# Patch embedding and second feed-forward product in 16-bit parts, attention applied through four array quarters, and engine orders written out

### Which function is being tuned?

```python
t = xp @ w_patch + b_patch                          # (16*64, 768) @ (768, 192)
q, k, v = split(layernorm(t) @ w_qkv)               # 12 heads of 64
attn = softmax(q @ k.T * 64 ** -0.5)
t = (attn @ v) @ w_out + b_out + t
g = gelu(layernorm(t) @ w_ff1 + b_ff1)              # 768 wide
h = g @ w_ff2 + b_ff2 + t                           # (768, 192)
# second attention on layernorm(h): 12 heads of 16, heads mixed by W_l before and by
# W_w after the softmax, then attn + lamb * (3 (attn - I) @ attn + attn), @ v, @ W_proj
h = h + that
xi = clip(round(layernorm(h) / 0.02), -128, 127)    # int8
h = h + (xi @ weight_t) * 0.0002 + bias
```

### What was edited?

- From tile 1 on, the patch embedding is three 16-bit products. ScalarE makes the high part of `x`, GpSimd the rest; the patch weights are split once.
- The second feed-forward product is three 16-bit products, with the same split of the GELU output.
- `attend` places its 64x64 products so that four in a row use four different quarters of the array; before, consecutive products used two. The output weight's rows are permuted to match, and one semaphore replaces two.
- The per-cycle lists of all engines are written out for all tiles, in new orders, and the dummy matmuls inside the cycles are gone; those ahead of the first cycle stay.

```diff
             def patch(t, done, prev):
-                pe.wait_ge(S["x_loaded"][t % 2], 16 * (t // 2 + 1))
...
+                if t == 0:
...
+                else:
+                    if t == 1:
+                        pe.wait_ge(wp_split, 1)
+                    pe.wait_ge(S["x_lo_ready"], t)
+                    for a in range(BLOCKS):
+                        last = product(bank(a1_psum, 0, DIM), x_hi[:, a, :], x_lo[:, a, :], wp_hi[:, a, :], wp_lo[:, a, :], a == 0, a == BLOCKS - 1)

-            def attend(t, done, prev, j):
+            def attend(t, done, prev):
...
+                for k in range(HB):
                     for i in range(TILE_IMAGES):
...
+                        for a in (2 * k, 2 * k + 1):
+                            for hd in range(2):
+                                rows, down = slice(hd * TOKENS, (hd + 1) * TOKENS), (hd + a) % 2 * DH
+                                last = fp32_product(a2_psum[down:down + DH, hd, place], v_f1[rows, i, a, :], pt_f[rows, a, toks])

             def mlp_down(t, done, prev):
...
-                pe.wait_ge(S["gelu_ready"][0], done)
-                pe.wait_ge(S["gelu_ready"][1], done)
+                pe.wait_ge(S["gl_lo_ready"], done)
                 for a in range(BLOCKS):
-                    last = fp32_product(bank(a2_psum, 0, DIM), gl[:, a, :], w2_f[:, a, :], a == 0, a == BLOCKS - 1)
+                    last = product(bank(a2_psum, 0, DIM), gl_hi[:, a, :], gl_lo[:, a, :], w2_hi[:, a, :], w2_lo[:, a, :], a == 0, a == BLOCKS - 1)

 # ScalarE
+            def x_split(t, done, prev):
+                act.wait_ge(S["x_loaded"][t % 2], 16 * (t // 2 + 1))
+                if t > 1:
+                    act.wait_ge(S["patch_done"], t)
+                nc.scalar.activation(x_hi[:, :, :], x_f[:, t % 2, :, :], ACT.Copy).then_inc(S["x_hi_ready"], 1)
...
+            x_split(*step_args(1))
             weight_hi(0, wqkv_hi[:, :, 0, :], wqkv_f[:, :, 0, :])

 # GpSimd
+            def x_split(t, done, prev):
+                pool.wait_ge(S["x_hi_ready"], t)
+                nc.gpsimd.tensor_tensor(x_lo[:, :, :], x_f[:, t % 2, :, :], x_hi[:, :, :], ALU.subtract).then_inc(S["x_lo_ready"], 1)
+            def gelu_split(t, done, prev):
+                pool.wait_ge(S["gl_hi_ready"], done)
+                freed(pool, S["ff2_done"], prev)
+                nc.gpsimd.tensor_tensor(gl_lo[:, :, :], gl[:, :, :], gl_hi[:, :, :], ALU.subtract).then_inc(S["gl_lo_ready"], 1)
...
+            zeros()
+            x_split(*step_args(1))
             pool.wait_ge(consts_ready, 1)
             norm1(*first)

 # TensorE
-            def cycle(a0, a1, a2, b1, b2, b3, fill=0):
...
+            patch(*step_args(1)); flip_probs(*step_args(0)); attend(*step_args(0))
+            project_out(*step_args(0)); tr1(*step_args(1)); tr2(*step_args(0))
...
+            tr4(*step_args(6)); ffn(*step_args(6)); flip_mprobs(*step_args(7))
+            mix2(*step_args(7)); flip_mixed(*step_args(7)); apply_once(*step_args(7))
+            apply_twice(*step_args(7)); mproject(*step_args(7)); tr4(*step_args(7))
+            ffn(*step_args(7))
```

More of the change, by code:

```diff
@@ L187, in vit_layer @@
         S["x_loaded"] = [sem(f"x_loaded{j}") for j in range(2)]
-        for n in ("q_done q_ready k_done k_ready v_done v_ready pt_done pt_ready o_done o_hi_ready o_lo_ready ff1_done gelu_ready "
+        for n in ("q_done q_ready k_done k_ready v_done v_ready pt_done pt_ready o_hi_ready o_lo_ready ff1_done gelu_ready "
                   "r_done r_ready at_done at_ready").split():
@@ L197, in step_args @@
             return t, t + 1, t
[L199 to L206, removed]
         def freed(engine, s, prev):
@@ L282, in _ @@
             sp.dma_start(mix2_in[HALF:HALF + 1, :], b_w.partition_broadcast(1)).then_inc(back_loaded, 16)
-            for t in range(2, 5):
-                load_x(t, t - 1)
+            sp.wait_ge(S["patch_done"], 1)
+            load_x(2, 0)
+            for t in range(3, 5):
+                load_x(t, t - 2)
             for t in range(0, TILES - 5):
-                load_x(t + 5, t + 4)
+                load_x(t + 5, t + 3)
                 store(t, t + 1)
@@ L348, in key_blocks @@
                 pool.wait_ge(S["mk_ready"], done)
+                if isinstance(prev, int) and prev == 0:
+                    pool.wait_ge(mix_ready, 1)
                 freed(pool, S["mixed_done"], prev)
@@ L416, in _ @@
             norm1(*first)
-            zeros()
+            softmax1(*first)
             carry1(*first)
-            softmax1(*first)
+            norm1(*step_args(1)); norm2(*step_args(0)); x_split(*step_args(2))
             mixing()
-            for c in range(CYCLES):
-                cycle(*stages(c))
+            gelu_split(*step_args(0)); carry1(*step_args(1)); carry2(*step_args(0))
+            softmax1(*step_args(1)); norm3(*step_args(0)); norm1(*step_args(2))
+            key_blocks(*step_args(0)); norm2(*step_args(1)); v_share(*step_args(0))
@@ new lines, in _ @@
+            carry3(*step_args(0)); carry1(*step_args(2)); x_split(*step_args(3))
+            gelu_split(*step_args(1)); carry2(*step_args(1)); softmax1(*step_args(2))
+            softmax2(*step_args(0)); norm3(*step_args(1)); key_blocks(*step_args(1))
+            norm1(*step_args(3)); x_split(*step_args(4)); norm2(*step_args(2))
+            norm4(*step_args(0)); v_share(*step_args(1)); carry4(*step_args(0))
+            carry3(*step_args(1)); gelu_split(*step_args(2)); softmax2(*step_args(1))
@@ new lines, in _ @@
+            carry2(*step_args(2)); carry1(*step_args(3)); softmax1(*step_args(3))
+            norm1(*step_args(4)); norm3(*step_args(2)); key_blocks(*step_args(2))
+            norm2(*step_args(3)); v_share(*step_args(2)); norm4(*step_args(1))
+            carry3(*step_args(2)); carry4(*step_args(1)); x_split(*step_args(5))
+            carry1(*step_args(4)); softmax2(*step_args(2)); gelu_split(*step_args(3))
+            carry2(*step_args(3)); softmax1(*step_args(4)); norm1(*step_args(5))
+            norm3(*step_args(3)); norm2(*step_args(4)); carry1(*step_args(5))
@@ new lines, in _ @@
+            key_blocks(*step_args(3)); v_share(*step_args(3)); x_split(*step_args(6))
+            carry3(*step_args(3)); norm4(*step_args(2)); carry4(*step_args(2))
+            gelu_split(*step_args(4)); carry2(*step_args(4)); softmax1(*step_args(5))
+            softmax2(*step_args(3)); norm3(*step_args(4)); norm1(*step_args(6))
+            norm2(*step_args(5)); key_blocks(*step_args(4)); x_split(*step_args(7))
+            carry1(*step_args(6)); norm4(*step_args(3)); carry4(*step_args(3))
@@ new lines, in _ @@
+            v_share(*step_args(4)); gelu_split(*step_args(5)); carry2(*step_args(5))
+            carry3(*step_args(4)); softmax2(*step_args(4)); norm3(*step_args(5))
+            softmax1(*step_args(6)); norm1(*step_args(7)); norm2(*step_args(6))
+            key_blocks(*step_args(5)); v_share(*step_args(5)); carry3(*step_args(5))
+            norm4(*step_args(4)); gelu_split(*step_args(6)); carry2(*step_args(6))
+            carry4(*step_args(4)); carry1(*step_args(7)); softmax1(*step_args(7))
@@ new lines, in _ @@
+            softmax2(*step_args(5)); norm3(*step_args(6)); key_blocks(*step_args(6))
+            norm2(*step_args(7)); v_share(*step_args(6)); carry3(*step_args(6))
+            norm4(*step_args(5)); carry4(*step_args(5)); gelu_split(*step_args(7))
+            carry2(*step_args(7)); softmax2(*step_args(6)); norm3(*step_args(7))
+            key_blocks(*step_args(7)); v_share(*step_args(7)); norm4(*step_args(6))
+            carry3(*step_args(7)); softmax2(*step_args(7)); carry4(*step_args(6))
@@ L548, in _ @@
             weight_hi(1, wqkv_hi[:, :, 1, :], wqkv_f[:, :, 1, :])
+            weight_hi(2, wqkv_hi[:, :, 2, :], wqkv_f[:, :, 2, :])
             q_copy(*first)
-            weight_hi(2, wqkv_hi[:, :, 2, :], wqkv_f[:, :, 2, :])
+            k_copy(*first)
             weight_hi(3, wo_hi[:, :, :], wo_f[:, :, :])
+            patch_weights()
+            exp1(*first)
+            v_copy(*first)
+            pt_copy(*step_args(0))
             act.wait_ge(vectors_loaded, 16 * 4)
             weight_hi(4, w1_hi[:, :, :], w1_f[:, :, :])
-            k_copy(*first)
@@ L555, in _ @@
-            exp1(*first)
+            o_split(*step_args(0), 0); o_split(*step_args(0), 1)
+            second_weights()
             weight_hi(5, mw_hi[:, :, :], mw_f[:, :, :])
-            v_copy(*first)
-            for c in range(CYCLES):
-                cycle(*stages(c))
+            x_split(*step_args(2)); h1_affine(*step_args(1)); h2_affine(*step_args(0))
+            q_copy(*step_args(1)); k_copy(*step_args(1)); gelu(*step_args(0))
+            exp1(*step_args(1)); v_copy(*step_args(1)); pt_copy(*step_args(1))
@@ new lines, in _ @@
+            y_split(*step_args(1)); r_copy(*step_args(0)); key_blocks(*step_args(1))
+            a_copy(*step_args(0)); mv_split(*step_args(1)); at_copy(*step_args(0))
```

(118 more changed lines are left out.)

262 lines of the change are left out of this document (138 added, 124 removed).

### What did one profiled run look like?

How to read it: one execution, slowest core, us unless ns; L and a number is a source line. 1 busy time by engine, 2 the same in 40 slices (tenths; PEclk the granted TensorE clock), 3 DMA queues, 4 the chain that set the end, 5 groups by cost and what they waited for, 6 DMA issues and landing times.

```text
span 298.4 us, 8662 instructions
## 1 busy us (share of the span) xinstructions
PE 263.9 (88%) x3626; PEld 215.8 (72%) x3626; DVE 185.3 (62%) x414; ACT 134.7 (45%) x303; POOL 89.4 (30%) x146
## 2 busy tenths in 40 slices
PE   3646999996999999999999999999998797987893
PEld 3434777884699969987997999699967774852671
DVE  3458954576577588568847975886587446427023
ACT  1165237354535753674468247635753462141110
POOL 0100630216061435343343404351434431132101
PEclk9999999999999999999999999999999959799797
DMA  5991100100010002000200000000000000000000
GB/s 189 403 330 51 53 2 3 40 19 0 2 55 0 4 3 69 2 3 0 68 2 2 3 15 2 2 16 0 5 0 15 2 2 0 14 2 0 15 1 13
DMA packets 5194, 10.53 MB, mean 35 GB/s; under 512 B 1380, under 2 KB 2628, under 8 KB 5156
## 3 DMA queue, kind: packets, MB, share of 16 engines
q1 hardware_dynamic: 5156, 9.99, 10.3%
HBM read 9.20 MB, written 0.79 MB: 33 GB/s over the span
## 4 chain that ended last, share of the span: by engine, by line
PE 72%; DVE 11%; DMA 4%; issue 4%; SPq 3%; ACT 2%; POOL 2%; POOLq 0%; DVEq 0%; ACTq 0%
PE a_psum L847 15%; PE b_psum L847 12%; PE a_psum L884 11%; PE b_psum L1029 7%; DMA w_f<-in_w_ff 4%; PE a_psum L925 4%; PE b_psum L1038 3%; PE a_psum L852 3%; DVE xn L607 2%; PE a_psum L874 2%; PE b_psum L1012 2%; PE b_psum L1054 2%; PE a_psum L945 2%; PE b_psum L874 2%; PE b_psum L852 1%
## 5 line engine op out<-in xcount | busy, mean ns | idle before, releaser
L309 POOL TENSOR_TENSOR ve<-mv,eps_c 128x1 f32<-128x1 f32 x32 | 6.1, 190 | 118.5 <-DVE mv L602 118.4
L325 POOL TENSOR_TENSOR p<-e,row_inv 128x768 f32<-128x768 f32 x8 | 12.8, 1594 | 61.1 <-DVE row_inv L673 61.1
L884 PE MATMUL a_psum<-h1s_hi,wqkv_hi 128*128 128x128 f16 x96 | 21.1, 220 | 4.5 <-DVE wqkv_lo L584 2.4
L847 PE MATMUL a_psum<-wp_f,x_f 128*128 128x192 f32 x96 | 19.0, 352 | 5.2 <-DMA wp_f<-in_w_patch 5.2
L852 PE MATMUL b_psum<-wqkv_hi 128*128 128x384 f16 x84 | 21.4, 348 | 2.3 <-ACT wqkv_hi L428 2.3
L1029 PE MATMUL b_psum<-mkw,mq_f 97*64 97x384 f32 (+1 forms) x128 | 23.2, 505 | 0.0
L435 ACT ACTIVATE h<-a_psum,channels_c 128x128 f32<-128x128 f32 (+1 forms) x32 | 12.8, 450 | 21.3 <-PE a_psum L874 21.3
L847 PEld LDWEIGHTS a_psum<-wp_f,x_f 128*128 128x128 f32 x96 | 17.5, 207 | 5.4 <-issue 5.2
L884 PE MATMUL a_psum<-h1s_rest,wqkv_hi 128*128 128x128 f16 x96 | 21.0, 219 | 0.0
L884 PE MATMUL a_psum<-h1s_rest,wqkv_lo 128*128 128x128 f16 x96 | 21.0, 219 | 0.0
L884 PE MATMUL a_psum<-h1s_hi,wqkv_lo 128*128 128x128 f16 x96 | 21.0, 219 | 0.0
(11 more groups left out here) (165 smaller groups left out, 820.0 us busy)
## 6 DMA issues: line engine op xcount, KB each, us to landing
x_f<-in_x SPq DMA_DIRECT2D x8, 384.0 KB, 3.0
wqkv_f<-in_w_qkv SPq DMA_DIRECT2D x3, 768.0 KB, 8.7
w_f<-in_w_ff SPq DMA_DIRECT2D x1, 768.0 KB, 9.7
out_h<-res SPq DMA_DIRECT2D x8, 96.0 KB, 1.7
wp_f<-in_w_patch SPq DMA_DIRECT2D x1, 576.0 KB, 4.0
wo_f<-in_w_out SPq DMA_DIRECT2D x1, 576.0 KB, 8.7
w_f<-in_w_ff SPq DMA_DIRECT2D x1, 576.0 KB, 12.9
mw_f<-in_mw_qkv SPq DMA_DIRECT2D x1, 432.0 KB
```

Of the source, the lines that this page charges most:

```text
L325: nc.gpsimd.tensor_tensor(p1[:, :, :].rearrange("p (a b) m -> p b a m", b=2), e1_banks, inv.to_broadcast([P, 2, PAIRS, TOKENS]), ALU.mult) ...
L847: return nc.tensor.matmul(dst, a, b, start=first, stop=last)
L884: last = nc.tensor.matmul(ps, left, right, start=(n == 0), stop=(n == len(steps) - 1))
```

### How fast was the old version?

| what | value |
|---|---|
| profiled execution, its own time | 300.31 us |
| its span | 298.4 us |
| TensorE matmul busy | 263.9 us (88%) |
| VectorE, ScalarE, GpSimd busy | 185.3, 134.7, 89.4 us |
| 0 to 45 us | TensorE busy 30.18 us, granted clock 1.00 |
| 45 to 75 us | TensorE busy 26.30 us, clock 1.00 |
| 270 to 298.4 us | TensorE busy 20.17 us, clock 0.87 |
| DMA rate in the second slice of 40 | 403 GB/s |
| chain that ended last | TensorE 72%, VectorE 11%, DMA 4% |

### Faster or slower?

The kernel now needs 14.1% more time.

The changed kernel takes 342.72 us, median of four runs (342.22 to 344.69), against 303.88 us for the kernel before (299.74 to 306.62): a ratio of 1.1414 with a 95% interval of 1.1346 to 1.1482. The profiled execution took 342.22 us, its span is 340.4 us, and the mean granted clock is 0.876. Some executions come out slower at a lower granted clock, and the ratios leave these out, among them two of the four of the changed kernel with dummies (342.39 and 342.96 us).

A forecast was written before the change was run, and what follows sets the result against it. The prediction took TensorE to bound the full pipeline: 15 us saved, minus 3 for orders and 4 for the late start, gives 8 off 306.4 us, and a little more from a shorter drain: 297 us, between 285 and 306.

The forecast's parts named there:

- TensorE sets the pace, so 15 us that it no longer does come off the end: Full pipeline: TensorE busy 34.88 of 35 us; fifteen cheaper products save 9 us, attention on four array quarters 6 us.
- the 1.5 us taken for the new form: TensorE's eighteen 128x192 16-bit products, first start to last, against about 2.1 us a tile for the old form.
- GpSimd and ScalarE have room for the splits; 3 us for the orders: Full pipeline: splits add 2 us a tile on ScalarE, 3 on GpSimd; 3 us allowed for orders making TensorE wait.
- The late start costs 4 us: Kernel start: ScalarE's first weight split stands behind the second x tile's split, 4 to 5 us later; counted as 4 us.
- The dummies are set at zero: Removed dummy matmuls: what they delayed and the clock they held were set against each other, at zero.
- The other side: half clock in fill and drain, 312 us: Without dummies, some 20 us of fill and drain work takes 20 us more; with late start, 312 us; no separate chance.

### Why was the prediction wrong?

The prediction was 297 us; the kernel takes 342.7 us, 14.1% more than the kernel before (ratio 1.1414). The step that failed is that TensorE would go on setting the pace, so that work taken off it comes off the time, with 3 us allowed for the orders. In the four full cycles TensorE's work did fall, from 111.5 to 105.7 us, but the cycles grew from 112.0 to 126.1 us, because TensorE now waits for VectorE.

**The main cause is the written-out orders.** With the orders and the four attention quarters (and the one semaphore for two that came with them), the float32 products and the dummy matmuls (`keep_warm`) being those of before, the kernel took 323.85 us against 299.74 us (ratio 1.0792), although the quarters save TensorE about 6 us. A full cycle took 31.8 us instead of 28.0, at full clock: TensorE was busy 109.5 of 127.1 us, where it had been busy 111.5 of 112.0. TensorE's steps stand close behind the VectorE steps that release them. With the 16-bit products also back, nearly the same waits appear (5.0 us for the softmax shift `e` in the four full cycles of the changed kernel), and the four cycles take 126.1 us: their whole loss is there without the 16-bit products. Which of the moved steps costs how much was not tried one by one.

**The missing dummies are the second part.** Taking them out of that run gave 334.57 us (ratio 1.1108, 3.2 points more), 9.2 us of it in the drain. Under the old orders with the new products, taking them out cost 8.4 us (330.8 against 322.4): the drain took 57.9 us at a granted clock of 0.52 instead of 47.5 us at 0.89, and the start 2.0 us less. The Trainium skill (TensorE: Matmul & The Clock Gate, "What's actually happening") says that TensorE's clock is throttled by default and that activity releases it; the drains at 0.52 with 288 matmuls and at 0.89 with 358 agree with it.

**The 16-bit products are the third.** Put on top, with the splits that they need, they brought the kernel from 1.1108 to 1.1414, 3.1 points. In the traces of these two runs 5.0 us of it lie ahead of the embedding of tile 3, where TensorE waited 6.9 instead of 0.2 us for ScalarE's first weight split, and 4.0 us between the embedding and the feed-forward sum of the last tile, which was not taken apart.

**Put in first, the products cost more, so the shares do not simply add.** Under the old orders with their dummies the products with their splits took 322.4 us against 302.7 (ratio 1.0696), nearly as much as the orders alone; both together, dummies kept, came to 1.0986. With one part of the changed kernel put back at a time, the old orders give back 4.5 points, the dummies 4.3 and the float32 products 3.1. The orders come first either way, but by no more than the intervals of these ratios.

Under the old orders the products' loss in the full cycles comes from their splits on GpSimd, which hold up VectorE. This was shown by itself: two dead GpSimd subtractions of that size per cycle, whose results nobody reads, in the otherwise unchanged kernel before took it from 300.64 to 324.68 us. VectorE's operations `xr` and `xc` (the scaling and clipping ahead of the int8 layer, 128x192 values) took 1.59 us beside them, and 0.26 us before. The delay then brings VectorE's `xn` (the normalised values, 128x192) behind another GpSimd operation, where it too takes 1.59 us. The Trainium skill (SBUF — State Buffer, "SBUF: two separate sides") says that VectorE and GpSimd share one pair of ports to SBUF, the on-chip memory, as an exclusive lock: a GpSimd operation, or a VectorE operation in a two-port mode or with two inputs in SBUF, gets the pair for the whole instruction if it starts first. The rows of `xr` agree: it started 0.19 us behind the first dead operation and ended about 0.14 us after it. Another row goes further: one `xn` started behind the first of eight GpSimd operations in a row, took 7.43 us and ended 0.13 us after the eighth.

The steps of the prediction, one by one:

- *TensorE sets the pace, so 15 us that it no longer does come off the end.* The saving was there: the attention products fell from 13.3 to 7.4 us, and an embedding took 1.65 instead of 2.11 us from first start to last end. That is nearer 0.5 than 0.6 us for each of the fifteen products (the 1.5 us taken for the new form left out the length of its last product), so 13 rather than 15 us. The inference was the mistake. The kernel before was bound by TensorE because nothing else was late; a 28.0 us cycle without a visible wait says nothing of how small the slack behind it was. With VectorE making the rests instead of GpSimd, the new products under the old orders still took 28.8 us in most cycles and 314.9 us in all.
- *GpSimd and ScalarE have room for the splits; 3 us for the orders.* Busy time was the wrong measure. GpSimd had 24 of 35 us free and was still the wrong place, because its long operations hold up another engine's short ones (1.59 instead of 0.26 us). And the 3 us stood for orders that alone cost 24 us: nothing in the rows gave that figure, since the new lists were never followed step by step against VectorE's.
- *The late start costs 4 us.* The first weight split began 6.0 us later (16.09 against 10.10 us), and at the embedding sum of tile 1 2.9 us were left against the kernel before, 5.6 us against the run with the same orders and float32 products. This term was right in kind and about right in size.
- *The dummies are set at zero.* Taking them out cost 8 to 13 us in three pairs of runs.
- *The other side: half clock in fill and drain, 312 us.* The lower clock came (0.78 of full between 45 and 75 us, 0.56 in the drain), but 20 us was too much for it, and it stood alone, where the orders and the splits cost more. The sum is also off: 20 us on top of 297 are 317.

### What carries over to other kernels?

A list of engine steps is tuned as a whole: the distance on TensorE between a step and what it waits for is part of the design, and a new list has to be followed on VectorE's queue before a cheaper product is counted as time. Idle time on GpSimd is not free while VectorE runs short operations that read and write SBUF; a dead operation on the idle engine, put where the new one is to go, prices that in one run. Dummy matmuls in a drain that is a chain of waits are removed only with the drain's clock in view.

### What did the runs show of the hardware?

- A GpSimd operation that nobody waits for slowed a kernel by 24 us: each 128x768 subtraction took 1.64 us and stretched the VectorE operation that started behind it from 0.26 to 1.59 us; part of the 24 us came from later meetings that this delay brought about.
- Operations of GpSimd that follow each other without a gap can hold up one VectorE operation all along: a 128x192 `xn` took 7.43 us behind eight of them, 3.15 us at the same place in the kernel before, and 0.38 us beside none. Between two dead operations VectorE did come in, so this is not always so, and why was not tried.
- Which engine starts first decides such a meeting, and 0.2 us are enough to turn it round. VectorE's `xn` took 0.32 us when it started 0.17 us ahead of GpSimd's operation, and 1.59 us when it started 0.03 us behind it. A change elsewhere in the kernel can turn the order round.
- In the changed kernel 64x64 float32 products in four quarters of the array cost the same whether they are scores or attention products: 7.5 and 7.4 us for 384 records, against 13.3 us for the attention products in two quarters before.
- Seventy dummy matmuls more in the drain made it 10.4 us shorter (47.5 against 57.9 us), at a granted clock of 0.89 instead of 0.52.
